# Attention stacks in rows 16 partitions apart, filled by group of four heads, with the fills moved within the expert layer

## What was changed

The projection weights and biases of q and k are reordered so that partition g x 32 + d x 4 + j holds dimension d of head j of group g: ScalarE copies the four weight matrices at the end of the first expert layer, and 16 small loads bring the biases during the second recurrent layer. Each stack transfer now carries one part of one group of four heads (a quarter of the bytes) to 8 rows 16 partitions apart; there are 48 of them in each attention, group by group, with a semaphore for each group, and stage g waits for its own. GpSimd clears whole stacks after the first selection product of the expert layer; the fill of Va moves to the start of the layer, and ScalarE's two fills go. The diff, whole but for its file header:

```diff
@@ -99,7 +99,7 @@
 
         env.update(FQ=FQ, FD=FD)
 
-        env.update(q_in=q_in, w_landed=ctx.enter_context(nc.semaphore("w_landed")))
+        env.update(q_in=q_in, w_in=w_in, w_landed=ctx.enter_context(nc.semaphore("w_landed")))
         env.update(table_scrap=sb("table_scrap", [P, 1]))
         env.update(stored=ctx.enter_context(nc.semaphore("stored")), own_slot=sb("own_slot", [P, BATCH]))
         load_inputs(env, x_in, w_in, own_in)
@@ -395,6 +395,11 @@
 
                 for cols in (slice(0, PAIRS * P), slice(PAIRS * P, E_COLS)):
                     sp.dma_start(own["WE"][:, cols], env["e_in"][:, cols]).then_inc(own["experts_landed"], 16)
+                for x, name in enumerate(BIASES):
+                    a = WL[name][0]
+                    rows = env["w_in"][:, a:a + 1].rearrange("(d g j) o -> g d j o", d=HD, g=HG)
+                    for g in range(HG):
+                        sp.dma_start(own["QB"][g * JH * HD:(g + 1) * JH * HD, x:x + 1], rows[g], allow_slow_non_contiguous=True).then_inc(own["biases_landed"], 16)
 
         @block.tensor
         def _(pe):
@@ -863,9 +868,10 @@
             act.activation(cwT[0:96, :], select_bank(0)[0:96, :].bitcast(BF16)[:, 0:N], ACT.Copy).then_inc(wcopied, 1)
             prefetch_table(act, env, ACT.Sqrt)
             if clear == "all":
-                for stack in (env["Qs"], env["Ks"]):
-                    rest = stack[64:P].bitcast(F32).rearrange("p h n -> p (h n)")
-                    act.activation(rest, w("zeros")[64:P].to_broadcast([P - 64, AH * N // 2]), ACT.Copy)
+
+                for x, name in enumerate(BIASES):
+                    act.activation(env["WQ"][:, x, :].rearrange("p (g d j) -> p g d j", g=HG, d=HD),
+                                   w("w" + name[1:]).rearrange("p (d g j) -> p g d j", d=HD, g=HG), ACT.Copy)
 
         @block.gpsimd
         def _(pool):
@@ -874,6 +880,8 @@
             pool.memset(cwT[96:P, :], 0.0).then_inc(zeroed, 1)
             pool.wait_ge(zeroed, 2)
             pool.sem_inc(const, 1)
+            if clear == "all":
+                clear_values(pool, env, cleared)
             for i in range(ITEMS):
                 pool.wait_ge(silu_ready, i + 1)
                 pool.wait_ge(up_copied, i + 1)
@@ -882,8 +890,9 @@
                     pool.wait_ge(prod, i)
                 pool.tensor_tensor(product[:, i, :], sil[:, i % 2, :], ups[:, i % 2, :], ALU.mult).then_inc(prod, 1)
             if clear:
-                pool.wait_ge(prod, ITEMS)
-                clear_stacks(pool, env, clear == "all", cleared)
+
+                pool.wait_ge(selected, 1)
+                clear_stacks(pool, env, clear == "all")
 
         @block.vector
         def _(dve):
@@ -1222,10 +1231,10 @@
 
 
 Q_REPEATS = [(0, 3), (1, 2), (2, 1)]
-ROWS = HD * sum(n for _, n in Q_REPEATS)
-QROWS = ROWS + 3
+ROW_STEP = P // HD
 HG = 4
 JH = AH // HG
+BIASES = ("bq1", "bk1", "bq3", "bk3")
 TWO_MINUS_ONES = float(np.uint32(0xBF80BF80).view(np.float32))
 
 
@@ -1267,24 +1276,24 @@
 
     nc = env["nc"]
     sb = lambda name, shape, dt=F32: ctx.enter_context(nc.sbuf_tensor(name, shape, dt))
-    return dict(Qs=sb("Qs", [P, AH, N], BF16), Ks=sb("Ks", [P, AH, N], BF16), Va=sb("Va", [P, TPG, AH * 32]))
-
-
-def clear_stacks(pool, env, first, cleared):
-
-
-
-    Qs, Ks, Va = env["Qs"], env["Ks"], env["Va"]
+    return dict(Qs=sb("Qs", [P, AH, N], BF16), Ks=sb("Ks", [P, AH, N], BF16), Va=sb("Va", [P, TPG, AH * 32]),
+                QB=sb("QB", [P, len(BIASES)]), WQ=sb("WQ", [P, len(BIASES), P]), biases_landed=ctx.enter_context(nc.semaphore("biases_landed")))
+
+
+def clear_values(pool, env, cleared):
+
+    values = env["Va"][:, :, :].rearrange("p t c -> p (t c)")
+    pool.memset(values, 0.0).then_inc(cleared, 1)
+    pool.wait_ge(cleared, 1)
+    pool.memset(values.rearrange("p (k c) -> p k c", c=32)[:, :, HD:HD + 1], 1.0)
+
+
+def clear_stacks(pool, env, first):
+
     flat = lambda t: t.bitcast(F32).rearrange("p h n -> p (h n)")
-    values = Va[:, :, :].rearrange("p t c -> p (t c)")
-    jobs = [(flat(Qs[32:64]), 0.0)]
+    pool.memset(flat(env["Qs"][0:P] if first else env["Qs"][0:32]), 0.0)
     if first:
-        jobs += [(flat(Ks[32:64]), TWO_MINUS_ONES), (values, 0.0),
-                 (values.rearrange("p (k c) -> p k c", c=32)[:, :, HD:HD + 1], 1.0)]
-    for n, (rows, value) in enumerate(jobs):
-        if n:
-            pool.wait_ge(cleared, n)
-        pool.memset(rows, value).then_inc(cleared, 1)
+        pool.memset(flat(env["Ks"][0:P]), TWO_MINUS_ONES)
 
 
 def attention(env, name, causal):
@@ -1308,7 +1317,7 @@
         projected = sem("projected")
         q_step, k_step = sem("q_step"), sem("k_step")
         v_ready = sem("v_ready")
-        stacked = sem("stacked")
+        stacked = [sem(f"stacked{g}") for g in range(HG)]
         full = sem("full")
         free = sem("free")
         split = sem("split")
@@ -1325,29 +1334,34 @@
         OB = banks[6]
         ring_bank = lambda s, kind, n=0: banks[(4, 5, 7)[RING[(s, kind, n)] % RB]]
         target = X if causal else XN
+        bias_of = lambda name: env["QB"][:, BIASES.index(name):BIASES.index(name) + 1]
 
 
         beside = [(pq, pk) for pq, n in Q_REPEATS for pk in range(n)]
 
-        def stack(eng, parts, of, part, landed, side):
-
+        def stack(eng, parts, of, part, g, side):
+
+            heads = slice(g * JH, (g + 1) * JH)
             for at_row in range(len(beside)):
                 if beside[at_row][side] == part:
-                    eng.dma_start(of[HD * at_row:HD * (at_row + 1), :, :], parts[:, part, :]).then_inc(landed, 16)
+                    eng.dma_start(of[at_row:P:ROW_STEP, heads, :], parts[g * JH * HD:(g + 1) * JH * HD, part, :]).then_inc(stacked[g], 16)
 
         @block.sync
         def _(sp):
-            for part in range(3):
-
-                sp.wait_ge(q_step, (2, 4, 5)[part])
-                stack(sp, qparts, Qs, part, stacked, 0)
-                sp.wait_ge(k_step, (2, 4, 5)[part])
-                stack(sp, kparts, Ks, part, stacked, 1)
+            for g in range(HG):
+                for part in range(3):
+
+                    if g == 0:
+                        sp.wait_ge(q_step, (2, 4, 5)[part])
+                    stack(sp, qparts, Qs, part, g, 0)
+                    if g == 0:
+                        sp.wait_ge(k_step, (2, 4, 5)[part])
+                    stack(sp, kparts, Ks, part, g, 1)
             for s in range(1, HG + 1):
 
                 sp.wait_ge(free, RING[(s, "mt", 0)] + RB + 1)
                 hg = s - 1
-                sp.dma_start(Qs[ROWS:QROWS, hg * JH:hg * JH + JH, :], mT[:, hg % 2, :]).then_inc(mrows[hg], 16)
+                sp.dma_start(Qs[len(beside):len(beside) + 3, hg * JH:hg * JH + JH, :], mT[:, hg % 2, :]).then_inc(mrows[hg], 16)
 
         @block.gpsimd
         def _(pool):
@@ -1368,8 +1382,10 @@
 
         @block.tensor
         def _(pe):
-            pe.matmul(banks[0], w("wq" + sfx), XT[:, :], start=True, stop=True).then_inc(projected, 1)
-            pe.matmul(banks[1], w("wk" + sfx), XT[:, :], start=True, stop=True).then_inc(projected, 1)
+
+            grouped = lambda name: env["WQ"][:, BIASES.index(name), :]
+            pe.matmul(banks[0], grouped("bq" + sfx), XT[:, :], start=True, stop=True).then_inc(projected, 1)
+            pe.matmul(banks[1], grouped("bk" + sfx), XT[:, :], start=True, stop=True).then_inc(projected, 1)
             to_tokens(pe, banks[2], XT, w("wv" + sfx), True, True).then_inc(projected, 1)
             pe.wait_ge(masks, 3)
 
@@ -1429,9 +1445,9 @@
                                        start=(kt == 0), stop=(kt == TPG - 1))
                     mm.then_inc(pv_done, 1)
 
-                if s == 0:
-
-                    pe.wait_ge(stacked, 16 * 2 * len(beside))
+                if first is not None:
+
+                    pe.wait_ge(stacked[first], 16 * 2 * len(beside))
                 if second is not None:
                     pe.wait_ge(mrows[second], 16)
                 scores(0, 0)
@@ -1480,8 +1496,9 @@
         def _(act):
             act.sem_inc(exped, 2)
             act.sem_inc(o_copied, 1)
+            act.wait_ge(env["biases_landed"], 16 * HG * len(BIASES))
             act.wait_ge(projected, 2)
-            act.activation(kf[:, :], banks[1], ACT.Identity, bias=w("bk" + sfx)).then_inc(k_step, 1)
+            act.activation(kf[:, :], banks[1], ACT.Identity, bias=bias_of("bk" + sfx)).then_inc(k_step, 1)
             act.wait_ge(k_step, 1)
             act.activation(kparts[:, 0, :], kf[:, :], ACT.Copy).then_inc(k_step, 1)
             act.wait_ge(k_step, 3)
@@ -1516,8 +1533,9 @@
             dve.tensor_copy(idb[:, :], w("ident")).then_inc(masks, 1)
             dve.tensor_copy(mnT[:, :], w("negT")).then_inc(masks, 1)
             dve.tensor_copy(mnQ[:, :], w("negQ")).then_inc(masks, 1)
+            dve.wait_ge(env["biases_landed"], 16 * HG * len(BIASES))
             dve.wait_ge(projected, 1)
```

(2 more changed lines are left out.)

## What the kernel has to compute

```python
# L1_ffn, run before and after L1_attn: route each token to 4 of 16 experts
y = einsum('nei,ne,ehi->nh', silu(hg) * hu, cw, Wd) + shared
# L1_attn (L3_attn is the same with a causal mask)
q = (x @ wq + bq).reshape(B, S, 16, 8).transpose(0, 2, 1, 3)
k = (x @ wk + bk).reshape(B, S, 16, 8).transpose(0, 2, 1, 3)
scores = einsum('bhqd,bhkd->bhqk', q, k) / sqrt(8)
out = einsum('bhqk,bhkd->bhqd', softmax(scores), v)
...
```

## Baseline

| what | before |
|---|---|
| median of 3 runs | 889.59 us |
| lowest and highest run | 887.47 and 943.89 us |
| the profiled execution: span of the slowest core | 888.4 us |
| spans of the eight cores in it | 881.7 to 888.4 us |
| PE busy | 641.7 us (72%) |
| DVE busy | 545.0 us (61%) |
| ACT busy | 371.8 us (42%) |
| GpSimd (POOL) busy | 222.4 us (25%) |
| transfers of q parts and k parts into the stacks | 12 and 12, 128.0 KB each |

### Its profile

One profiled execution on the slowest core, in us unless ns is written; L12 is line 12 of the kernel. 1 busy time (PEld: TensorE's weight loads), 2 busy tenths in 40 slices (PEclk: granted clock), 3 DMA queues, 4 the chain that ended last, 5 costly groups with the idle time before them and its releaser, 6 DMA issues. The chain is left out here.

```text
span 888.4 us, 10729 instructions; the slowest of 8 cores (881.7 to 888.4 us)
## 1 busy us (share of the span) xinstructions
PE 641.7 (72%) x3625; PEld 387.1 (44%) x3625; DVE 545.0 (61%) x1432; ACT 371.8 (42%) x596; POOL 222.4 (25%) x280
## 2 busy tenths in 40 slices
PE   0999768999999969979965524994864516524984
PEld 0885554444444537758832411221442304311543
DVE  5567945777777774537859525943768487324722
ACT  1453446666666633335543500474522422200561
POOL 1100413344443424437417000000433104000000
PEclk9999669999999979999978756897777556756996
DMA  9000000000000000002000042000000000042000
GB/s 285 14 1 0 1 25 1 1 1 1 1 2 1 1 1 1 1 14 82 1 0 1 0 49 22 2 2 1 0 1 0 0 0 1 0 48 24 2 2 12
DMA packets 5311, 13.45 MB, mean 15 GB/s; under 512 B 552, under 2 KB 3848, under 8 KB 4872
## 3 DMA queue, kind: packets, MB, share of 16 engines
q1 hardware_dynamic: 4824, 9.77, 5.7%
q10 hardware_dynamic: 432, 2.99, 1.0%
HBM read 9.25 MB, written 0.26 MB: 11 GB/s over the span
## 5 line engine op out<-in xcount | busy, mean ns | idle before, releaser
L1556 DVE TENSOR_REDUCE a_mx<-PS 128x1 f32<-128x512 f32 (+3 forms) x128 | 67.0, 580 | 58.6 <-PE PS L1396 30.3
L1502 ACT ACTIVATE a_Pb<-PS 128x1024 f32<-128x1024 f32 (+3 forms) x64 | 53.4, 866 | 108.8 <-PE PS L1411 56.3
L1394 PE MATMUL PS<-Ks,Qs 128*128 128x512 bf16 (+3 forms) x128 | 45.9, 398 | 60.3 <-issue 55.0
L1817 PE MATMUL PS<-XT,W 128*128 128x512 f32 (+1 forms) x112 | 61.8, 664 | 0.0
L471 ACT ACTIVATE r_gates<-PS,W 128x256 f32<-128x256 f32 x96 | 41.1, 476 | 46.0 <-PE PS L428 42.8
L1394 PEld LDWEIGHTS PS<-Ks,Qs 128*128 128x128 bf16 x128 | 12.6, 103 | 94.4 <-issue 56.2
L2150 DVE TENSOR_TENSOR XN<-XN,PS 128x1024 f32<-128x1024 f32 x32 | 38.8, 1211 | 20.5 <-ACT ms_xt L1962 17.9
L422 PE MATMUL PS<-XT,W 128*128 128x256 f32 x192 | 49.3, 395 | 1.2 <-DMA own_slot<-own 1.2
L1361 POOL CAST a_ms<-a_mx 128x16 bf16<-128x16 f32 x8 | 1.6, 197 | 185.4 <-DVE a_mx L1556 185.4
L428 PE MATMUL PS<-r_c,W 128*128 128x256 f32 x192 | 47.7, 385 | 0.0
L1969 ACT ACTIVATE XN<-PS 128x1024 f32<-128x1024 f32 x32 | 33.0, 1031 | 23.5 <-PE PS L1849 23.4
(11 more groups left out here) (398 smaller groups left out, 1633.8 us busy)
## 6 DMA issues: line engine op xcount, KB each, us to landing
W<-w ACTq DMA_DIRECT2D x1, 1900.0 KB, 16.2
W<-w SPq DMA_DIRECT2D x1, 1900.0 KB, 19.7
WE<-e SPq DMA_DIRECT2D x1, 1536.0 KB, 11.1
Qs<-a_qparts SPq DMA_DIRECT2D x12, 128.0 KB
Ks<-a_kparts SPq DMA_DIRECT2D x12, 128.0 KB
X<-x ACTq DMA_DIRECT2D x2, 512.0 KB, 7.6
X<-x SPq DMA_DIRECT2D x2, 512.0 KB, 7.2
r_w_raw<-q SPq DMA_DIRECT2D x1, 560.0 KB, 7.6
```

The costliest lines, as they stand in the source:

```text
L1394: mm = pe.matmul(bank[:, 0:cols], Qs[:, h, qt * P:(qt + 1) * P], Ks[:, h, 0:cols], start=True, stop=not causal)
L1502: act.activation(Pb[:, kt % 2, 2 * pair:2 * pair + 2, q0:N], PS[:, 2 * pair:2 * pair + 2, q0:N], ACT.Exp).then_inc(exped, 1)
L1556: take(s, kind, n, lambda bank: dve.tensor_reduce(mx[:, s % 2, qt * JH + j:qt * JH + j + 1], bank[:, 0:cols], AX_X, ALU.max))
L1817: pe.matmul(banks[6 + (7 * v + k) % 2][0:rows, :], env["W"][:, a:a + rows], XT[:, bass.ds(b * N, N)], start=True, stop=True).then_inc(p1_f ...
```

## Expected

The prediction took the kernel to be bound by waits and not by work where the change acts. Casts 7.7 + 3.3 and attentions 11 + 6 sum to 28 us, so 889.6 becomes about 861 us, range 850 to 874.

## Timing with the edit

The kernel now needs 3.5% less time.

The change takes 858.10 us (median of 4 runs, 857.45 to 859.13) against 888.82 us for the kernel before: ratio 0.9652, 95% interval 0.9637 to 0.9668. That is 30.7 us, or 3.5%, faster. The 888.82 us is the median of four runs of the kernel before, the three of the first table and one more of 888.05. Medians here take in every run, and ratios only the runs in the chip's fast state, which leaves out the one of 943.89 us.

What follows compares the result with a forecast made beforehand.

Steps and rivals of the forecast that it cites:

- The start wait: First attention: stage 0 needs only the first quarter of the bytes, so it starts near 527, some 16 us sooner.
- The way to slower that was forecast: Both attentions: small strided transfers hold the queue 1.3 us, stage 2 comes 17 and 22 us later, about 918 us; chance 0.03.
- Stage 2 waits for the row-maxima transfer behind 48 others: First attention: the row-maxima transfer stands behind the stack transfers at a median 646 ns, giving about 551 against 561.7.
- that term, 11 and 6 us: Attentions: gain left once stage 2 waits for the row maxima, 11 us in the first and 6 us in the second.
- The casts: 7.7 and 3.3 us: Expert layers: routing casts on DVE shrink without fills beside them, 7.7 us less in the first, 3.3 us in the second.
- the later fills cost nothing: Expert layers: moved fills, 3.5 us each, run beside products that read PSUM, with no return of the cost expected.

## Review

### Why the prediction was right, and where its sizes were off

The prediction of 861 us, against the measured 858.1, rested on three steps: the wait for the stack transfers shrinks, the routing casts lose their wait for GpSimd's fills, and the row-maxima transfer becomes the new limit of stage 2. All three happened; its sizes met by luck in part, and it missed what the row spacing does. The experiments named here ran on another chip than the change.

The main cause: before, PE and DVE stood idle for 28.6 and 28.5 us in the two attentions, until all twelve stack transfers had landed; after, the first products come 9.1 us after the first transfer, and stage 2 comes 32.9 and 32.4 us after it instead of 47.1 and 41.9: a gain of 14.2 and 9.4 us, 23.6 of the 30.7 us. Another 8.5 us comes from the expert layers, where no fill holds up the routing casts, and 2.2 us is given back at the end of the second attention.

- **The start wait goes, because stage 0 needs a quarter of the bytes.** This held; the first product came 19.5 us sooner, where some 16 were forecast. With the groups kept and the rows adjacent again the first product came 10.4 us after the first transfer, so the grouping alone takes 18.2 of the 19.5 us. The prediction gave the spacing no part, and in the full change it has a small one: with it the queue issues a transfer in 587 ns instead of 666, which brings stage 2 forward by 3.9 us in each attention.
- **The spacing as a lever of its own was missed.** With whole transfers into rows 16 apart the first product came after 16.9 us instead of 28.6, at 111 GB/s instead of 60, and that kernel's ratio to the kernel before, 0.9666, is the change's own, 0.9652, within the intervals. So each part alone brings most of what both bring: the groups need fewer bytes, the spacing moves them faster. They do not add up, because with groups the issue of 48 transfers is the limit and not the data. The way to slower that was forecast, a strided transfer that holds the queue for 1.3 us, did not come: the strided one held it for 0.587 us, less than the adjacent one.
- **Stage 2 waits for the row-maxima transfer behind 48 others.** This held, and was shown: issued from ScalarE's queue, that one transfer let stage 2 start 5.3 and 8.2 us sooner, and the kernel went to a ratio of 0.9547 to the kernel before.
- **The size of that term, 11 and 6 us, was too small.** It measured 14.2 and 9.4 us. The sum put stage 2 some 37 us behind the first transfer and it came after 32.9: the first twelve transfers were issued in 7.7 us instead of 9.9, where the last one alone had held the queue for 2.02 us before; issue and landing of the row maxima took 2.1 us instead of the 3.7 allowed; the other 36 took 0.64 us each, as good as the 0.65 supposed.
- **Nothing given back was named.** Later in the second attention 2.2 us were: PE waited 9.5 us ahead of stage 2, and the granted clock of the 9.9 us behind it was 0.86 instead of 1.00. That the lower clock costs this time is shown: over 48 cores of six kernels the stretch took 41.6 us wherever it had the full clock and 43.8 to 44.2 us wherever its mean was 0.93. That the wait brings the lower clock is likely: all 24 cores of the three kernels with a wait of 9.4 us or more had 0.93, and of the 24 with 1.3 us or less ten had 1.00. But two of these had 0.93 too: with the row maxima on ScalarE's queue, where the wait is 0.4 to 1.3 us, the stretch took 41.6 us on three cores and 42.5 to 43.8 on five.
- **The casts: 7.7 and 3.3 us.** Measured 7.3 us on cores like the profiled one, but only 3.4 on the other half, where two of the three casts were through before the first fill began; the median is 5.4 us. The second layer gave 3.1 us. With the fills put back ahead of the first selection the second layer lost its 3.0 us, and in the first five cores of eight took 51.7 to 54.2 us instead of 44.0, four of them cores that left the recurrent layer as early as those of the change; the three others left it late and had their casts done before the fills. That the later fills cost nothing held too: the expert products beside them kept their time.

The overestimate in the casts (11.0 against 8.5 us) and the time given back (2.2) together met the underestimate in the attentions (17 against 23.6), so by luck 861 us lay nearer to 858.1 than its terms did to theirs.

### What to carry to other kernels

When a stage waits for a block of data, ask first how much of it the first step needs, and then what stands behind the smaller transfers in the same queue: 48 issues of 0.63 us held back a 12 KB transfer by 5 to 8 us until it had a queue of its own. A transfer that fills few partitions gains much from partitions far apart where the data is the limit (16.9 us to the first product instead of 28.6), and little where the issue is (0.08 us for each transfer). Place GpSimd fills where DVE runs products that read PSUM, not beside its casts, and read several cores before sizing such a collision, since some meet it and some miss it.

### What the runs showed of the hardware that was not expected

- The same 128 KB transfer moved at 60 GB/s into 8 adjacent partitions and at 111 GB/s into 8 partitions 16 apart.
- The issue of a 32 KB transfer of 32 pieces took 587 ns with target rows 16 apart and 666 ns with adjacent ones.
- The recorded time of a 1 KB packet is no fixed cost of its target rows: it was 39 ns with either spacing in transfers of 32 KB, and in whole transfers of 128 KB 140 ns with adjacent rows and 78 ns with rows 16 apart.
- A 64-column cast that takes 0.20 us was held for 8.47 us by three GpSimd fills in a row, the second and third of which waited for nothing. In the kernel before, where each fill waited for the one ahead of it, three casts each came through after one fill (3.53, 3.27 and 1.57 us).
